# Masked attention scores held in four PSUM banks until the exponential, three banks for turned tiles

**Profile.** The page is one execution under the profiler, slowest core; times in us unless marked ns, Lnnn a source line. Parts: engine busy times, 40 slices in busy tenths (PEclk is TensorE's granted clock), DMA queues, the critical chain, the costliest instruction groups (busy, mean ns, idle before and its releaser), DMA issues.

```text
span 635.6 us, 13437 instructions
## 1 busy us (share of the span) xinstructions
PE 618.8 (97%) x3755; PEld 481.6 (76%) x3755; DVE 452.7 (71%) x1302; ACT 407.9 (64%) x883; POOL 294.2 (46%) x362
## 2 busy tenths in 40 slices
PE   8999999999999999999999987999999999999996
PEld 7678897899878899788997766666666666666663
DVE  5766563555646456463343689999999999999995
ACT  5453331622546235452223589999999999999994
POOL 5330434022520133400223600778788888888883
PEclk9999999999999999999999998999999999999998
DMA  3010110311434012351107899888888888888812
GB/s 120 18 50 18 35 50 1 117 34 35 147 144 157 21 63 83 137 175 34 34 18 264 167 336 365 195 192 189 191 185 188 190 190 184 191 187 186 189 52 67
DMA packets 48804, 82.58 MB, mean 130 GB/s; under 512 B 5120, under 2 KB 13952, under 8 KB 48640
## 3 DMA queue, kind: packets, MB, share of 16 engines
q1 hardware_dynamic: 48336, 82.07, 49.0%
q10 hardware_dynamic: 432, 0.07, 0.1%
HBM read 52.76 MB, written 29.36 MB: 129 GB/s over the span
## 4 chain that ended last, share of the span: by engine, by line
PE 62%; ACT 27%; issue 8%; DVE 1%; DMA 1%; ACTq 0%; DVEq 0%
ACT v L1681 19%; PE ps_v L109 6%; PE ps_v L110 6%; PE ps_v L111 6%; ACT p_t L1666 6%; PE ps_u L109 5%; PE ps_u L111 5%; PE ps_u L110 5%; PE ps_z L1301 5%; PE ps_z L1306 4%; PE ps_z L1302 4%; PE ps_p L568 3%; PE ps_t L90 2%; PE ps_s L1717 2%; ACT o_t L1676 1%
## 5 line engine op out<-in xcount | busy, mean ns | idle before, releaser
L1681 ACT ACTIVATE v<-v,low 128x512 f32<-128x512 f32 x256 | 177.9, 731 | 0.2 <-DVE low L1703 0.2
L1703 DVE CUSTOM_DVE_ANT_0 v<-ps_s,pL 128x512 f32<-128x512 f32 x256 | 166.1, 684 | 3.6 <-PE ps_s L1717 2.2
L90 PEld LDWEIGHTS ps_t<-ident,v_raw 128*128 128x128 f32 x1024 | 111.2, 141 | 31.5 <-ACT p_t L1666 6.4
L1717 PE MATMUL ps_s<-pL,pH 128*128 128x512 f32 x256 | 122.6, 480 | 4.2 <-DVE low L1703 1.1
L90 PE MATMUL ps_t<-ident,v_raw 128*128 128x128 f32 x1024 | 122.8, 244 | 3.4 <-ACT p_t L1666 1.6
L1642 POOL TENSOR_TENSOR fold<-v 128x512 f32<-128x512 f32 x60 | 77.3, 1288 | 65.7 <-ACT v L1681 65.7
L951 POOL TENSOR_TENSOR v_l<-v,v_h 128x512 fp32r<-128x512 f32 x16 | 20.7, 1295 | 154.7 <-ACT v_h L1090 154.7
L1666 ACT ACTIVATE p_t<-ps_t 128x512 f32<-128x512 f32 x144 | 86.1, 598 | 2.4 <-PE ps_t L90 2.4
L1731 DVE COPY p_t<-ps_t 128x512 f32<-128x512 f32 x112 | 76.8, 685 | 2.8 <-PE ps_t L90 2.8
L1717 PEld LDWEIGHTS ps_s<-pL,pH 128*128 128x128 f32 x256 | 47.9, 187 | 36.7 <-issue 23.5
L1134 DVE TENSOR_TENSOR ut<-ps_u,ut 128x512 fp32r<-128x512 f32 x44 | 30.4, 690 | 51.4 <-ACT ut L983 51.4
(11 more groups left out here) (269 smaller groups left out, 1201.7 us busy)
## 6 DMA issues: line engine op xcount, KB each, us to landing
pH<-qk_dram SPq DMA_DIRECT2D x64, 256.0 KB, 6.8
pL<-qk_dram SPq DMA_DIRECT2D x64, 256.0 KB, 7.7
qk_dram<-qk SPq DMA_DIRECT2D x12, 512.0 KB, 3.4
x_ln<-in_x SPq DMA_DIRECT2D x16, 256.0 KB, 2.9
x_res<-in_x SPq DMA_DIRECT2D x16, 256.0 KB, 2.6
x_dram<-v SPq DMA_DIRECT2D x16, 256.0 KB, 3.1
v_sb<-v_dram SPq DMA_DIRECT2D x16, 256.0 KB, 9.3
x<-x_dram SPq DMA_DIRECT2D x16, 256.0 KB, 2.9
```

Of the source, the lines that this page charges most:

```text
L90: return pe.transpose(out.bitcast(F32R), raw, ident[:, :])
L1681: act.activation(s_ring[:, n % RING, :], s_ring[:, n % RING, :], ACT.Exp, bias=low[:, n:n + 1], scale=-1.0, accum_out=total).then_inc(p_do ...
L1703: dve.tensor_tensor_reduce(s_ring[:, n % RING, :], ps_s[S_BANK[n]][:, :], mask[:, n // HEADS, :], -SCALE, 3.0e38, ALU.add, ALU.min, low[:, ...
L1717: pe.matmul(ps_s[S_BANK[n]][:, :], q_st[par][:, h, it * 128:(it + 1) * 128], k_st[par][:, h, :], start=True, stop=True).then_inc(s_mm, 1)
```

**Old kernel.**

| what | us |
|---|---|
| median of 3 runs | 635.46 (634.51 to 636.29) |
| profiled execution, its own time | 637.37 |
| profiled execution, span | 635.6 |
| PE busy (share of the span) | 618.8 (97%) |
| DVE busy | 452.7 (71%) |
| ACT busy | 407.9 (64%) |
| POOL busy | 294.2 (46%) |
| 256 exponentials (L1681, ACT) | 177.9 |
| 256 masked maxima (L1703, DVE) | 166.1 |
| 144 copies of turned tiles (L1666, ACT) | 86.1 |
| 112 copies of turned tiles (L1731, DVE) | 76.8 |

**Computes.**

```python
qkv = h @ W
qkv = qkv.reshape(Bn, Nn, 3, H, HEAD_DIM).transpose(2, 0, 3, 1, 4)
q, k, v = (qkv[0], qkv[1], qkv[2])
mask = jnp.where(adj == 0, -jnp.inf, 0.0)
scores = jnp.einsum('bhid,bhjd->bhij', q, k) / np.sqrt(HEAD_DIM) + mask
attn = jax.nn.softmax(scores, axis=-1)
out = jnp.einsum('bhij,bhjd->bhid', attn, v)
```

**Modification.** The masked scores are written back to their own PSUM bank and the exponential reads them there and writes to the ring. The waits for a free ring place move from VectorE to ScalarE, and a score bank is reused after the exponential (`p_done`) instead of the maximum (`s_max`). There are four score banks instead of three and three banks for turned tiles instead of four; tile 13 of each batch is copied by ScalarE instead of VectorE; the value products run in four runs of four instead of two of eight, and some copies are placed earlier.

```diff
-    T_BANKS = 4
-    COPIER = "DDAAADAADADADADA"
+    T_BANKS = 3
+    COPIER = "DDAAADAADADAAADA"
...
-    COPY_AFTER = [3, 3, 0, 0, 0, 2, 0, 1, 1, 1, 1, 0, 2, 0, 2, 0]
+    COPY_AFTER = [1, 1, 0, 0, 0, 1, 0, 1, 1, 1, 1, 0, 1, 0, 1, 0]
...
-    PV_AT = {8: 8, 14: 8}
+    PV_AT = {8: 4, 10: 4, 12: 4, 14: 4}
...
-    S_BANKS = 3
-    S_BANK = [n % S_BANKS for n in range(TILES - 1)] + [1]
+    S_BANKS = 4
+    T_BANK = [n % T_BANKS for n in range(TILES - 1)] + [1]
...
                 total = None if started(b, 1) and n in FOLDED else lsum[par][:, n:n + 1]
-                act.activation(s_ring[:, n % RING, :], s_ring[:, n % RING, :], ACT.Exp,
+                wait(act, t_mm, TILES * b + n - RING + 1)
+                if n in FOLDED and started(b, 1):
+                    wait(act, half_done, FOLDS * b + (n - RING) // HEADS + 1)
+                act.activation(s_ring[:, n % RING, :], ps_s[n % S_BANKS][:, :], ACT.Exp,
                                bias=low[:, n:n + 1], scale=-1.0, accum_out=total).then_inc(p_done, 1)
...
         wait(dve, s_mm, CREDIT + TILES * b + n + 1)
-        wait(dve, t_mm, TILES * b + n - RING + 1)
-        if n in FOLDED and started(b, 1):
-            wait(dve, half_done, FOLDS * b + (n - RING) // HEADS + 1)
         settle(dve, waits_met)
-        dve.tensor_tensor_reduce(s_ring[:, n % RING, :], ps_s[S_BANK[n]][:, :], mask[:, n // HEADS, :],
+        dve.tensor_tensor_reduce(ps_s[n % S_BANKS][:, :], ps_s[n % S_BANKS][:, :], mask[:, n // HEADS, :],
                                  -SCALE, 3.0e38, ALU.add, ALU.min, low[:, n:n + 1]).then_inc(s_max, 1)
...
-        wait(pe, s_max, TILES * b + n - S_BACK[n] + 1)
-        pe.matmul(ps_s[S_BANK[n]][:, :], q_st[par][:, h, it * 128:(it + 1) * 128],
+        wait(pe, p_done, TILES * b + n - S_BANKS + 1)
+        pe.matmul(ps_s[n % S_BANKS][:, :], q_st[par][:, h, it * 128:(it + 1) * 128],
```

More of the change, by code:

```diff
@@ L1483, in attention_stage @@
     PV_RANGE = [(sum(PV_AT.get(i, 0) for i in range(n)), sum(PV_AT.get(i, 0) for i in range(n + 1))) for n in range(TILES)]
-    S_BANKS = 3
-    S_BANK = [n % S_BANKS for n in range(TILES - 1)] + [1]
-    S_BACK = [next(k for k in range(1, TILES) if S_BANK[n - k] == S_BANK[n]) for n in range(TILES)]
+    S_BANKS = 4
+    T_BANK = [n % T_BANKS for n in range(TILES - 1)] + [1]
+    T_BACK = [next(k for k in range(1, TILES) if T_BANK[n - k] == T_BANK[n]) for n in range(TILES)]
     mask, q_st, k_st = keep["pL"][1][:, :, :].bitcast(F32), keep["q_st"], keep["k_st"]
@@ L1506, in attention_stage @@
     parts = [sb(f"parts{i}", [128, 2 * FOLDS, LEFT]) for i in range(2)]
-    ps_s = [ctx.enter_context(nc.psum_tensor(f"ps_s{i}", [128, N], F32)) for i in (1, 2, 0)]
-    ps_s.insert(0, ps_s.pop())
+    ps_s = [ctx.enter_context(nc.psum_tensor(f"ps_s{i}", [128, N], F32)) for i in (1, 2, 0, 3)]
+    ps_s.insert(0, ps_s.pop(2))
     EARLY_TILES = 2
@@ L1567, in copy_tile @@
         dst = p_t[par][:, h, :, it * 128:(it + 1) * 128]
-        src = ps_t[m % T_BANKS][:, :].rearrange("p (j i) -> p j i", j=T)
+        src = ps_t[T_BANK[m]][:, :].rearrange("p (j i) -> p j i", j=T)
         return dst, src
@@ L1800, in transposes @@
             else:
-                s, value = copied(n - T_BANKS, b) if n >= T_BANKS else copied(n - T_BANKS + TILES, b - 1)
+                m = n - T_BACK[n]
+                s, value = copied(m, b) if m >= 0 else copied(m + TILES, b - 1)
             wait(pe, s, value)
             for j in range(T):
-                mm = turned(pe, ps_t[n % T_BANKS][:, j * 128:(j + 1) * 128],
+                mm = turned(pe, ps_t[T_BANK[n]][:, j * 128:(j + 1) * 128],
                             s_raw[:, n % RING, j * 128:(j + 1) * 128], ident_r)
@@ L1858, in tail @@
             wait(pe, v_in[LAST_PAR], 16 * (LAST_B // 2 + 1))
-            wait(pe, s_max, TILES * LAST_B + 13)
+            wait(pe, p_done, TILES * LAST_B + 13)
             last_values(0, 0, T // 2)
@@ L1865, in tail @@
                 wait(pe, *copied(m, LAST_B))
-            wait(pe, s_max, TILES * B)
+            wait(pe, p_done, TILES * B)
             last_values(1, 0, T)
```

**Outcome.** The edit cost 7.3% of the run time.

The changed kernel takes 681.86 us (677.78 to 685.29, median of 6) where the kernel before takes 634.99 us: a ratio of 1.0733, with a 95% interval of 1.0711 to 1.0755. It is 46.9 us slower; 632.5 us was forecast. The profiled execution has a span of 676.0 us at a mean granted clock of 0.979 (before 635.6 us and 0.995).

A forecast was written before the change was run, and what follows sets the result against it. VectorE, ScalarE and TensorE were taken as all full. ScalarE's 0.20 us per batch saves 3.2 us in 16 batches; 635.5 less 3.2 plus 0.2 lost at start and end gives 632.5 us, range 625 to 641.

The forecast's parts named there:

- Three engines are full at once: Attention stage: in 25 us VectorE is busy 24.93, ScalarE 25.00, TensorE 24.64; winning needs less VectorE and ScalarE work.
- The exponential from PSUM saves 42 ns: ScalarE's sixteen exponentials per batch read PSUM instead of SBUF: 42 ns less each, 0.67 us per batch.
- VectorE's write to PSUM: Masked maximum on VectorE: writing PSUM assumed as fast as writing SBUF, which no row showed; 0.60 us per batch spare.
- Runs of four hold TensorE for about 0.96 us, which four banks should mostly hide.: Value products on TensorE: each shorter run takes about 0.96 us, mostly covered by the four score banks.
- Three banks for turned tiles: Transposes on TensorE: three banks instead of four serve them; named without a price.
- the tighter loop: Score banks: free only after the exponential, not the maximum, so TensorE leads ScalarE by four tiles at most.
- The moved copy: One copy in sixteen tiles goes from VectorE, losing 0.60 us per batch, to ScalarE, gaining 0.47 us.
- The rival for a slower end: Score, maximum, exponential, next score: ScalarE waits 0.5 us per batch, net loss 0.3, ending at 640 us; slower given 0.32.

**Why the prediction was wrong.**

The main cause: the change took from TensorE the lead by which it had kept VectorE and ScalarE fed, with one bank fewer for turned tiles, one more of their copies on ScalarE, and value products in four runs. The waits that follow go round the three engines, and neither VectorE nor ScalarE is full any more. Keeping the masked scores in PSUM isn't a cause of the loss: with that part alone undone the kernel took 682.06 us, the change 681.86 us. The copy that moved to ScalarE is that of tile 12, counted from 0.

The parts, each from kernels that differ in it alone (the kernel before took 634 to 635 us beside each):

| banks 4 and 3, masked scores in PSUM, and | two runs | four runs |
|---|---|---|
| tile 12 copied by VectorE | 654.22 | 663.34 |
| tile 12 copied by ScalarE | 660.90 | 681.86 |

- Regrouping the banks costs 18 us by itself, with the copies that they want earlier, on the kernel before (652.32 us, ratio 1.0280, interval 1.0263 to 1.0297). The four transposes of a tile wait for the copy three tiles back in place of four (two for tiles 15 and 1), and TensorE works in order, so the scores behind it wait too. TensorE waited 1.4 us per batch for ScalarE's copies, and the batch grew from 15.39 to 16.59 us.
- The two further runs of value products cost 9 us where VectorE copies tile 12, and 21 us where ScalarE does. On the kernel before, without the rest of the change, they cost 23 us (657.23 us), so what a part costs depends on what it is added to.
- ScalarE's copy of tile 12 costs 7 us with two runs and 19 us with four. It stands in ScalarE's queue right ahead of the copy of tile 13, for which the transposes of tile 15 wait: 0.95 us in the change, 0.47 us with tile 12 back on VectorE.
- At full clock the parts add up, with no more for two of them together: a batch takes 15.39 us before, 16.56 us with the banks regrouped and the scores in PSUM, 17.18 us with four runs too, and 17.60 us in the change. The copy of tile 12 is worth 0.42 us of it, and 0.43 us with two runs (16.99 against 16.56 us).
- The rest is TensorE's clock. It fell to 0.50 for some 3 us in seven of fourteen batches of the change, behind waits of 0.70 and 0.95 us, and such a batch took 18.36 to 19.09 us. The fourteen took 18.24 us on average, 0.64 us more than at full clock, which makes 9 us. That was the fastest of the six runs of the change (677.78 us, mean granted clock 0.979); the slowest had 685.29 us at 0.954. The wait of 0.95 us was there in the batches at full clock too, and with two runs the clock fell in only two of fourteen batches, so the wait alone doesn't bring the fall.

The steps of the prediction:

- Three engines are full at once, and time can be won only where VectorE and ScalarE get less work and no new wait eats it. The rows were right: ScalarE was busy for 25.00 of 25 us and VectorE for 24.93. What failed is that new waits were named and then taken at nothing. Where VectorE never idles, a wait that reaches it lengthens the batch, and the prediction put no term for TensorE's deliveries into its sum. After the change VectorE waited 40.0 us for scores.
- The exponential from PSUM saves 42 ns: this held. In the kernel before, the next instruction starts 0.62 us behind an exponential:

```profile
523.47 0.73 ACT L1681 ACTIVATE v<-v,low 128x512 f32<-128x512 f32 x1
...
524.09 0.21 ACT L1681 ACTIVATION_READ_ACCUMULATOR v<-v,low 128x1 f32 x1
```

In the kernel after it is 0.57 us:

```profile
525.51 0.69 ACT L1684 ACTIVATE v<-ps_s,low 128x512 f32<-128x512 f32 x1
...
526.08 0.21 ACT L1684 ACTIVATION_READ_ACCUMULATOR v<-ps_s,low 128x1 f32 x1
```

The Trainium skill, "Perfetto Trace Analysis", section "Optimizing Scalar/DVE Operations", gives ScalarE's fixed overhead as about 93 ns on SBUF and 51 ns on PSUM; the traces agree, with 0.05 us between these slots. But ScalarE waited 33.0 us for maxima over the whole kernel, and little of the gain reaches the end. With nothing else changed than the masked scores' way, a batch at full clock took 17.60 us by PSUM and 17.82 us by SBUF; with two runs and tile 12 on VectorE, where the release of a score bank changed too, it was 16.56 and 16.60 us.

- VectorE's write to PSUM was taken as equal to that to SBUF, which was a little off: a maximum behind another holds VectorE for 0.65 us in place of 0.61, and reading the accumulator takes 142 ns in place of 82. It didn't show in the time, as VectorE had idle time.
- "Runs of four hold TensorE for about 0.96 us, which four banks should mostly hide." This is a step that failed. The run does take 0.99 us, but it isn't hidden: four runs alone, on the kernel before, cost 23 us. Before, TensorE did six tiles at 0.6 us each between two runs and reached the second with its lead restored. With a run at every second tile two tiles and a run take it 2.32 us, where the batch of before gives two tiles 1.92; the lead runs out, and VectorE waited 1.4 us per batch. Spacing isn't all: with runs of four, four and eight at tiles 8, 11 and 14 the kernel before took 647.89 us; TensorE stood 0.6 us per batch before banks of turned tiles there, which may be why.
- Three banks for turned tiles were named and given no price. This step failed as well, by 18 us with nothing else changed but the places of the copies: the prediction looked for the tighter loop at the score banks, which got one more, and not at the banks that got one fewer. The Trainium skill, "Perfetto Trace Analysis", section "Identifying Performance Opportunities", under "Optimization Strategy", says that a gap that keeps coming back on the engine that should be full can mean too little PSUM for the next tile; the wait of the transposes is such a gap, 0.94 to 0.98 us at the same place in each of the fourteen batches.
- The moved copy was priced at 0.47 us of ScalarE's time per batch. The size was right, 0.42 us at full clock, but not the way: it came in through TensorE's wait for the copy behind it, and the prediction had no term for TensorE's clock, which fell behind such waits.
- The rival for a slower end, 640 us by the bank loop of score, maximum and exponential, had the right sign and the wrong loop: a score that waits for the exponential took 679.94 us, one that waits for the maximum 682.06 us, all else equal. It was also too small, half a value run for a batch, where the batch grew by 2.2 us at full clock.

What stays open: how much of the 18 us of the regrouped banks belongs to the earlier places of the copies, which moved with them; whether the copy of tile 12 placed behind that of tile 13 would cost less; and what, beside a wait of 0.95 us, decides whether the clock falls. None was tried.

**What to carry to other kernels.**

Where two or three engines are full at once, ask of a change first whose lead it shortens: for each resource that gets scarcer (a bank, a ring place) write down which instruction now waits for which, and how far back, and follow what stands behind it in the same queue. The pieces of work count too: here sixteen value products in four runs were slower than in two, since TensorE couldn't rebuild its lead between them. And two changes can together cost more than their sum, once TensorE's clock falls: 9 us and 7 us each alone, 28 us together here.

**What the runs showed of the hardware.**

- TensorE's granted clock went from 1.00 to 0.50 for about 3 us behind a stretch in which it waited 0.70 and 0.95 us but was otherwise at work (3.84 us busy of 5.50), in seven of fourteen batches; the wait of 0.95 us, within 0.03 us, was in all of them. A score then took 0.76 us in place of 0.46.
- VectorE's masked maximum written to PSUM: 710 ns in place of 684, and 142 ns in place of 82 for the read of its accumulator behind it.
